# Attention in a four-block graph network: VectorE's multiplication of the products by the reciprocals moves one step later

### What is the reference?

```python
def _L2_gnn_ref(h, W, adj):
    qkv = h @ W
    qkv = qkv.reshape(Bn, Nn, 3, H, HEAD_DIM).transpose(2, 0, 3, 1, 4)
    q, k, v = (qkv[0], qkv[1], qkv[2])
    mask = jnp.where(adj == 0, -jnp.inf, 0.0)
    scores = jnp.einsum('bhid,bhjd->bhij', q, k) / np.sqrt(HEAD_DIM) + mask
    attn = jax.nn.softmax(scores, axis=-1)
    out = jnp.einsum('bhij,bhjd->bhid', attn, v)
    return out.transpose(0, 2, 1, 3).reshape(Bn, Nn, OUT_DIM)
...
x = _layernorm(x + _L0_gnn_ref(x, adj, ...), axis=-1)
x = _layernorm(x + _L1_gnn_ref(x, adj, ...), axis=-1)
x = _layernorm(x + _L2_gnn_ref(x, L2_gnn_W, adj), axis=-1)
x = _layernorm(x + _L3_gnn_ref(x, ...), axis=-1)
```

### What was edited?

The lag of the multiplication goes from 11 to 12 steps. With eight steps to a round, the multiplication for the second graph of a pair moves from step 2 to step 3 of the round, and the one for the first graph from step 6 to step 7. VectorE copies turned weights in steps 1, 2, 4, 6 and 7. Within a step the multiplication keeps its place behind the maximum, the reciprocal and the copy, and ahead of the low parts of Q (step 1) and K (step 2). The products with the values stay at steps 0 and 4 of TensorE.

```diff
-        S_LAG, MAX_LAG, EXP_LAG, TURN_LAG, RC_LAG, AV_LAG, RC_COPY_LAG, OUT_LAG = 3, 4, 5, 7, 6, 9, 10, 11
+        S_LAG, MAX_LAG, EXP_LAG, TURN_LAG, RC_LAG, AV_LAG, RC_COPY_LAG, OUT_LAG = 3, 4, 5, 7, 6, 9, 10, 12
         ACT_TURNS = (1, 4, 6)
```

### Where does the old version spend its time?

How to read it: one execution, slowest core, us unless ns; L and a number is a source line. 1 busy time by engine, 2 the same in 40 slices (tenths; PEclk the granted TensorE clock), 3 DMA queues, 4 the chain that set the end, 5 groups by cost and what they waited for, 6 DMA issues and landing times.

```text
span 867.4 us, 16865 instructions
## 1 busy us (share of the span) xinstructions
PE 802.7 (93%) x4912; PEld 629.8 (73%) x4912; DVE 655.1 (76%) x1632; ACT 658.3 (76%) x1489; POOL 182.2 (21%) x250
## 2 busy tenths in 40 slices
PE   7998998988999999999999978999999998999995
PEld 6984336988778889898877436767666773598995
DVE  4878795767699988778666447888988895666784
ACT  3656595555798876999556868999999997858687
POOL 5620001110000202000000015445544530206400
PEclk9999999999999999999999988999999999999999
DMA  5350001000000000000000017556555630000023
GB/s 146 97 225 0 1 0 49 1 0 1 26 0 1 25 1 1 1 1 1 0 1 1 0 33 171 118 120 144 132 116 117 143 74 1 0 2 2 19 80 98
DMA packets 37797, 42.26 MB, mean 49 GB/s; under 512 B 5360, under 2 KB 23920, under 8 KB 37232
## 3 DMA queue, kind: packets, MB, share of 16 engines
q1 hardware_dynamic: 36320, 41.17, 18.9%
q10 hardware_dynamic: 1296, 0.42, 0.2%
q0 software_dynamic: 128, 0.00, 0.0%
HBM read 12.21 MB, written 4.19 MB: 19 GB/s over the span
## 4 chain that ended last, share of the span: by engine, by line
PE 53%; ACT 20%; DVE 13%; issue 10%; ACTq 1%; SPq 1%; DMA 1%; DVEq 1%
PE bank L1209 51%; ACT ring L1106 9%; DVE ring L739 2%; ACT hl_hi L1020 2%; ACT spl L1139 2%; ACT y_hi L1040 1%; ACT att_out L1122 1%; PE bank L1476 1%; SPq L418 1%; PE bank L1613 1%; ACT ring L1001 1%; ACT ring L1063 1%; DVE hl_lo L784 1%; DVE ring L774 1%; ACT ring L1199 1%
## 5 line engine op out<-in xcount | busy, mean ns | idle before, releaser
L1063 ACT ACTIVATE ring<-bank,bl 128x512 f32<-128x512 f32 (+1 forms) x252 | 154.4, 672 | 42.5 <-PE bank L1209 41.7
L1106 ACT ACTIVATE ring<-ring,den 128x256 f32<-128x256 f32 x256 | 127.7, 506 | 13.5 <-DVE den L804 12.6
L1209 PE MATMUL bank<-hl_hi,w_hi 128*128 128x512 f32 (+1 forms) x252 | 93.4, 371 | 2.6 <-ACT ring L1063 1.5
L804 DVE CUSTOM_DVE_ANT_0 ring<-bank,mbias 128x256 f32<-128x256 f32 x256 | 94.3, 416 | 1.8 <-PE bank L1209 1.8
L1209 PE MATMUL bank<-hl_lo,w_hi 128*128 128x512 f32 (+1 forms) x252 | 93.2, 370 | 0.0
L1209 PE MATMUL bank<-hl_hi,w_lo 128*128 128x512 f32 (+1 forms) x252 | 92.8, 368 | 0.0
L527 POOL CAST stk<-spl 32x1024 fp32r<-32x1024 f32 x64 | 66.1, 1032 | 100.5 <-DVE spl L840 90.9
L1209 PE MATMUL bank<-stk 128*128 128x256 f32 x256 | 72.8, 368 | 12.2 <-DVE den L804 9.8
L1476 PE MATMUL bank<-ident,ring 128*128 128x128 f32 x512 | 79.4, 278 | 2.7 <-ACT ring L1106 1.1
L1209 PEld LDWEIGHTS bank<-stk 128*128 128x128 f32 x256 | 41.8, 195 | 38.2 <-DVE den L804 21.6
L822 DVE COPY pts<-bank 128x512 f32<-128x512 f32 x80 | 55.0, 688 | 18.0 <-PE bank L1476 17.9
(11 more groups left out here) (245 smaller groups left out, 2210.0 us busy)
## 6 DMA issues: line engine op xcount, KB each, us to landing
stk<-spl SPq DMA_DIRECT2D x192, 128.0 KB, 2.4
ring<-in_x_tok SPq DMA_DIRECT2D x32, 128.0 KB, 2.4
X<-in_x_feat SPq DMA_DIRECT2D x4, 1024.0 KB, 7.9
out_x<-ring SPq DMA_DIRECT2D x32, 128.0 KB, 1.8
ring<-in_wih_t SPq DMA_DIRECT2D x4, 256.0 KB, 2.7
ring<-in_whh_t SPq DMA_DIRECT2D x4, 256.0 KB, 3.0
adjs<-in_adj SPq DMA_DIRECT2D x1, 256.0 KB, 2.9
adjt<-in_adj_t SPq DMA_DIRECT2D x1, 256.0 KB, 3.2
```

The source lines that it names most:

```text
L804: ins = dve.tensor_tensor_reduce(pr(j0)[:, h * N:(h + 1) * N], bank[S_BANK[j0]][:, h * N:(h + 1) * N], mbias[:, r, h, :], -1.0, -NEG, ALU. ...
L1063: act.activation(ring[:, 2 * gate + u, 0:width], bank[2 * gate + u][:, 0:width], ACT.Tanh if gate == 2 else ACT.Sigmoid, bias=bl[:, p - 1, ...
L1106: ins = act.activation(pr(j0)[:, h * N:(h + 1) * N], pr(j0)[:, h * N:(h + 1) * N], ACT.Exp, scale=-1.0, bias=den[:, j0, h:h + 1], accum_ou ...
L1209: return pe.matmul(o, l, r, start=first, stop=last)
```

### How long did it take before?

| what | value |
|---|---|
| time, median of 3 runs | 872.12 us (867.82 to 872.51) |
| the profiled execution: its time, its span | 869.24 us, 867.4 us |
| busy over the span: PE, DVE, ACT, POOL | 93%, 76%, 76%, 21% |
| masked maximum, L804 (two in a unit) | x256, 416 ns each |
| copy of turned weights on VectorE, L822 | x80, 688 ns each |
| exponential, L1106 (two in a unit) | x256, 506 ns each; idle before them 13.5 us, 12.6 of it for DVE den L804 |

### What happened to the run time?

Slower: a run takes 2.8% more time than it did.

The changed kernel takes 894.74 us (median of 4 runs, 892.88 to 896.76); the kernel before, measured beside it, takes 872.32 us. The medians lie 22.4 us apart; the ratio, estimated from the fast executions alone, is 1.0276 (95% interval 1.0244 to 1.0309), which would be 24 us. The profiled execution took 894.37 us, with a span of 892.6 us.

What follows compares the result with a forecast made beforehand. TensorE and VectorE, stalling each other, were taken to bound the round at 13.9 us, 1.4 more than now; over some 14 full rounds 20 us, of which 17 taken, gave 889 us, range 877 to 896.

Steps and rivals of the forecast that it cites:

- the discount in the sum: Whole attention loop: of 20 us over some 14 full rounds only 17 taken, as fill and drain rounds lack Q, K, V.
- TensorE stalls 1.1 to 1.3 us twice a round: Ahead of TensorE's turns of reciprocals: they wait for the later multiplications, in order, with scores and turns behind them.
- some was absorbed: Steady loop: part of TensorE's stalls is absorbed, as VectorE already idles for TensorE, 0.56 us before one copy.
- The round as a loop of two engines: Steady round through TensorE and VectorE: with the handovers 13.9 us, 1.4 more than now.
- Its four legs: From the early multiplication's end: TensorE 3.2 us, VectorE to the next product 4.3, TensorE 3.9, VectorE to its product 2.4.
- The hoped-for gain: ScalarE's wait for maxima behind the multiplication, 0.64 us before, shrinks: 0.3 us a round gained.
- The prediction's strongest other way: Stalls absorbed, ScalarE stays the limit and regains 0.3 us a round: 868 us; chance of faster by over 0.5%: 0.07.

Runs made afterwards that it cites:

- one had lengthened the instruction: Changed kernel, the later multiplication taking both factors from the output tile, TensorE's next turn of reciprocals waiting only for ScalarE's copy: 879.57 us, ratio 1.0096.
- one had made a new wait: Changed kernel with TensorE's turns of reciprocals and products and ScalarE's copy of the turned reciprocals also one step later: 892.05 us, ratio 1.0248.
- one had not delayed the signal: Kernel before, multiplications in their old place, only the signal that gives bank 2 back placed one step later in VectorE's program: 871.68 us, ratio 0.9994.

### Where the prediction went wrong, and what of it held

**The cause.** The kernel became 22.4 us slower because VectorE's multiplication is what gives the products' bank back to TensorE, and one step later it is too late. With the multiplication in its later place, at full length, but reading another bank, so that TensorE waited only for ScalarE's copy, the kernel took 868.03 us (871.75 us for the kernel before, measured beside it); with the bank held it took 894.74 us. The wait is worth 26.7 us, more than the whole loss.

**The step that failed is the discount in the sum.** The prediction took 1.4 us for each of some 14 full rounds, 20 us, and then only 17 us of it, because the rounds that fill and drain the loop have no Q, K and V. The 14 full rounds already left those rounds out, and they cost something too. There are 32 multiplications, so 31 intervals. The first 26 of them, 13 rounds, grew from 160.7 us (539.24 to 699.95) to 179.9 us (541.91 to 721.77), 19.2 us or 1.47 us a round. The last five, the drain, grew from 21.8 us (to 721.74) to 23.4 us (to 745.21), 1.6 us. And the first multiplication itself came later behind TensorE's first turn of reciprocals, 5.9 us for 4.6 us (turns at 536.0 and 534.6), 1.3 us that the sum put at nothing. Together they are 22.1 us where the prediction had 17. Outside this stretch the two profiled executions differ by another 1.4 us ahead and 1.7 us behind. Why stays open; ahead of it, from 515 to 534 us, the granted clock was 0.64 in the changed kernel and 0.73 before.

So 889 us was too low. The median of 894.74 us lies at the upper end of the range of 877 to 896 us, and by the ratio of 1.0276, on the 872.12 us that the prediction started from, the time would be 896.2 us, just past it. The forecast was 1.9% slower, and 2.8% was measured.

**"TensorE stalls 1.1 to 1.3 us twice a round"** held in kind and was slightly high: 0.96 and 1.05 us. Of these 2.0 us a round 1.45 us reached the round, as some was absorbed, as foreseen. The slack was there to be read in the trace before: the turns stood only some 0.2 us behind the ends of the multiplications, while the move was of 1.3 us. One detail was wrong: the turn of reciprocals does not overwrite the half of the bank that the multiplication reads. It writes the other half, and the products behind it overwrite the half that is read. The wait stands ahead of the turn all the same, so the stall is the same. By the Trainium skill, "PSUM — Partial Sum Buffer", section "PSUM bank collisions raise a hardware error", two engines have to be kept apart by bank and quadrant of partitions (by bank in the simple version), and not by address. The kernel does so; no run here shows what a turn would do that starts while the multiplication still reads.

**The round as a loop of two engines, 13.9 us for 12.4**, held: 13.83 us on average. Its four legs were forecast at 3.2, 4.3, 3.9 and 2.4 us. In the trace after, from the end of one multiplication (611.52) they are 3.26 us to VectorE's copy at 614.78, 4.19 us to the end of the next multiplication (618.97), 4.04 us to the copy at 623.01 and 2.30 us to the end of the third (625.31).

**The hoped-for gain** of 0.3 us a round, from maxima that come earlier when the multiplication stands behind them, was 0.2 us (12.38 to 12.16 us) once TensorE no longer waited for the multiplication. The prediction's strongest other way gave 868 us, if TensorE and VectorE shifted so that the stalls were absorbed. They were not, and that the kernel reading another bank took 868.03 us does not bear it out: there the stalls were taken away. What the change lacked was the freedom of the bank, not a better step.

**Both stops count.** With only the second graph's multiplication later the kernel took 884.98 us, with only the first graph's 884.53 us (879.90 and 880.49 us in the execution of each with the highest clock); a round rose by 0.62 and 0.71 us, together nearly the 1.45 us of both. That VectorE has a copy of turned weights ahead of the later place in step 7 and none in step 3 made little difference. VectorE's load was not the limit in the changed kernel, where it waited 42.7 us for TensorE's turns ahead of its copies.

### What carries over to other kernels?

Before an instruction off the critical path is moved later, look at who waits for the buffer that it frees, and at the time between its end and that reader's or writer's start. Here 0.2 us of slack met a move of 1.3 us, and two in-order engines stopped each other twice a round, at 0.7 us a stop. An instruction that reads a shared bank can be moved later at no cost only if nobody is about to write that bank. An experiment that takes a wait away should keep the length of the instruction, and its trace should be read before its time is: of three runs aimed at this wait that seemed to speak for the wrong theory, one had lengthened the instruction, one had made a new wait and one had not delayed the signal.

### What did the runs show of the hardware?

- A product on VectorE with both factors in SBUF took 1.24 us beside a cast of GpSimd, where the same product with one factor in a bank takes 0.42 us. It started at 613.79 us, the cast ran from 613.73 to 614.76, and the product ended at 615.03. The other product of that round took 0.54 us and also ended 0.28 us after a cast (607.69 and 607.41 us); behind the last cast such a product took 0.41 to 0.42 us. The Trainium skill, "SBUF — State Buffer", section "Who interferes with whom", says that a VectorE instruction with two SBUF inputs contends with a GpSimd instruction that reads SBUF, and that the later one is held until the first is done. The ends 0.27 and 0.28 us after those of the casts agree with that.
- A signal that was an instruction of its own on VectorE reached TensorE before the maxima and the copy ahead of it in the program had finished (603.59 us, against a second maximum that started at 603.63 and a copy at 603.98). A signal meant to come after work has to hang on that work.
- In the kernel whose turns and products were moved as well, some stops of TensorE were followed by stretches that were in part at the lower of its two clocks, 1.2 for 2.4 GHz. Its timeline and its granted clock by stretch (the third number from the end):

```profile
634.29 0.53 PE L1209 MATMUL bank<-stk 128*128 128x256 f32 x2 [1.64 <-DVE den L804]
...
636.03 1.94 PE L1209 MATMUL bank<-pts,ring 128*32 128x256 f32 x16
```

```profile
632.00:636.00 4.00, 2.36 (x12) 1.82 (x12) 4.00 (x19) 3.45 (x12) 2.06 (x2) 0.83 0.47 105
636.00:640.00 4.00, 4.00 (x35) 2.71 (x35) 0.45 (x3) 3.13 (x11) 0.61 (x2) 0.74 0.91 200
640.00:644.00 4.00, 4.00 (x38) 2.70 (x36) 4.00 (x17) 2.67 (x10) 3.00 (x5) 1.00 0.40 88
```

  After a stop of 1.64 us the products took 1.94 us for the usual 1.07, and VectorE was busy for 0.45 of 4 us. Four such stretches lengthened an interval from 7.02 to 8.6 us, 1.6 us each. The stop alone does not bring this: after the one of 1.65 us that ended at 607.93 the products took 1.07 us, and the clock from 604 to 616 us was 1.00. In the profiled execution of the changed kernel, with stops of about 1 us, the granted clock was 1.00 from 540 to 700 us, so the loss of its rounds is not one of clock.
